# A vision layer on eight cores: 1/deviation from 1/variance, and the residual added in two one-pass parts

**Profiler page.** One profiled execution on the slowest core, in us unless ns is written; L12 is line 12 of the kernel. 1 busy time (PEld: TensorE's weight loads), 2 busy tenths in 40 slices (PEclk: granted clock), 3 DMA queues, 4 the chain that ended last, 5 costly groups with the idle time before them and its releaser, 6 DMA issues.

```text
span 59.7 us, 1249 instructions; the slowest of 8 cores (58.6 to 59.7 us)
## 1 busy us (share of the span) xinstructions
PE 50.5 (85%) x426; PEld 35.3 (59%) x426; DVE 41.2 (69%) x126; ACT 35.2 (59%) x91; POOL 24.4 (41%) x37
## 2 busy tenths in 40 slices
PE   0999598997999967989999999999999684999500
PEld 0333368994846427969798868674766523498200
DVE  3406699999703998997898698785614496559750
ACT  5303249416456872679898995945532889399110
POOL 6940039999995600000030815999200000029100
PEclk9999999999999999999999999999999999999999
DMA  0698999999830000000000000000000000000003
GB/s 0 143 312 134 359 268 309 343 288 328 280 137 0 0 0 11 11 0 0 0 0 0 0 0 0 0 0 11 0 0 0 0 0 0 0 0 0 0 31 101
DMA packets 1157, 4.58 MB, mean 77 GB/s; under 512 B 128, under 2 KB 384, under 8 KB 1024
## 3 DMA queue, kind: packets, MB, share of 16 engines
q1 hardware_dynamic: 1152, 4.51, 25.8%
HBM read 4.32 MB, written 0.20 MB: 76 GB/s over the span
## 4 chain that ended last, share of the span: by engine, by line
PE 51%; DVE 23%; DMA 11%; issue 5%; ACT 5%; SPq 1%; DVEq 1%
DMA low<-in_low 11%; PE ps L509 7%; DVE ps L841 6%; PE ps L499 6%; PE ps L467 5%; PE ps L527 4%; PE ps L477 3%; PE ps L599 2%; DVE stats L895 2%; PE ps L349 2%; ACT gel L796 2%; PE ps L542 2%; DVE qg L1044 2%; DVE pick_row L827 2%; PE ps L404 1%
## 5 line engine op out<-in xcount | busy, mean ns | idle before, releaser
L349 PE MATMUL ps<-busy 128*128 128x512 bf16 x37 | 11.5, 451 | 1.7 <-DVE busy L817 1.5
L981 DVE TENSOR_REDUCE shift<-ps 128x2 fp32r<-128x512 f32 x12 | 7.7, 683 | 0.3 <-PE ps L499 0.3
L349 PEld LDWEIGHTS ps<-busy 128*128 128x128 bf16 x37 | 4.0, 113 | 6.2 <-issue 2.7
L775 ACT ACTIVATE prob<-ps 128x512 f32<-128x512 f32 x11 | 6.0, 595 | 2.5 <-PE ps L509 2.2
L339 POOL TENSOR_SCALAR gel<-gel,scal 128x256 int8<-128x256 f32 x2 | 2.1, 1052 | 11.1 <-ACT gel L796 11.1
L361 PEld LDWEIGHTS ps<-xp,pick_row 128*128 128x128 bf16 x126 | 5.4, 98 | 2.0 <-DVE xp L851 1.2
L361 PE MATMUL ps<-xp,pick_row 128*128 128x96 bf16 x126 | 5.7, 206 | 0.9 <-DVE xp L851 0.6
L841 DVE COPY_PREDICATED ps<-upper,ps 128x96 f32<-128x96 int32 (+4 forms) x24 | 6.2, 320 | 0.1
L321 POOL TENSOR_TENSOR V<-V,qkv 128x192 f32<-128x192 f32 x2 | 1.2, 594 | 12.0 <-ACT V L652 12.0
L294 POOL TENSOR_SCALAR pick_row<-low,early 128x512 bf16<-128x512 uint8 x2 | 3.8, 1890 | 4.5 <-DVE low L824 4.5
L499 PE MATMUL ps<-KK,Q 128*128 128x256 f32 x24 | 4.4, 302 | 0.3 <-ACT KK L652 0.3
(11 more groups left out here) (169 smaller groups left out, 117.0 us busy)
## 6 DMA issues: line engine op xcount, KB each, us to landing
ffn<-in_ffn SPq DMA_DIRECT2D x1, 1344.0 KB, 14.3
tok<-in_tok SPq DMA_DIRECT2D x1, 865.0 KB, 8.8
qkv<-in_qkv SPq DMA_DIRECT2D x1, 674.0 KB, 10.4
low<-in_low SPq DMA_DIRECT2D x1, 512.0 KB, 6.3
early<-in_cst SPq DMA_DIRECT2D x1, 432.0 KB, 4.1
owt<-in_owt SPq DMA_DIRECT2D x1, 388.0 KB, 14.6
out<-yb SPq DMA_DIRECT2D x2, 96.0 KB, 1.7
```

Source lines behind the costliest of these rows:

```text
L349: mm(ps[:, bank, :], busy[:, 0:P], busy[:], start=True, stop=True)
L775: ins = nc.scalar.activation(prob[:, n % 8], i, ACT.Exp, scale=DH ** -0.5)
L981: free(v.tensor_reduce(shift[:, s % 2, :, c], i.rearrange("p (t k) -> p t k", t=TT), axis=AX.X, op=ALU.max, negate=True), "rows", s, j)
```

**Starting point.**

| | us |
|---|---|
| time, median of 3 runs | 61.53 (61.51 to 61.88) |
| the profiled execution | 61.55 |
| its span (slowest core, core 3) | 59.7 |
| PE busy in the span | 50.5 (85%), 426 instructions |
| DVE busy | 41.2 (69%), 126 |
| ACT busy | 35.2 (59%), 91 |
| POOL busy | 24.4 (41%), 37 |

**Reference program.**

```python
h = tokens(x)                                # 256 tokens of 192 features per image
n = (h - mean(h)) / sqrt(var(h) + 1e-5)
h = h + softmax(q(n) @ k(n).T / 4) @ v(n) @ Wo + bo       # 12 heads of 16
n = (h - mean(h)) / sqrt(var(h) + 1e-5)
u = fake_quant(gelu(n @ W1q + b1), s_gelu)   # W1q, W2q: weights rounded to int8 steps
h = h + fake_quant(u @ W2q + b2, s_out)
```

**Patch.** In `layer_norm` VectorE now makes one reciprocal over both columns, of -2 times the variance (with epsilon), and with it the Newton step and the scaled root; before, it made the reciprocal of each deviation. In the second norm the factor of the scaling is a new element C_N of `scal`. GpSimd splits `hidb` into two fp32r parts. The residual goes into `outs` as two fp32r products per tile, after the last weighing, and the first product with Wo is made per tile, the second tile's behind the turn of the last heads.

```diff
+            pool.wait_ge(hidb_ready, 1)
+            gp.tensor_copy(hbh[:], hidb[:]).then_inc(hidb_ready, 1)
+            pool.wait_ge(hidb_ready, 2)
+            gp.tensor_tensor(hbl[:], hidb[:], hbh[:].bitcast(F32), ALU.subtract).then_inc(hidb_ready, 1)
...
-            def project_out(c, rows):
-                for t in range(TT):
-                    last = mm(outs[t], oT[0:rows, c, t * P:(t + 1) * P], owt[0:rows, O_WO + c * D:O_WO + (c + 1) * D],
-                              start=False, stop=(c == 1))
-                    if c == 1:
-                        filled(last, "out", t)
+            def residual_in(t):
+                mm(outs[t], id_r[:], hbh[:, t, :], start=True, stop=False)
+                mm(outs[t], id_r[:], hbl[:, t, :], start=False, stop=False)
+
+            def project_out(c, rows, t):
+                last = mm(outs[t], oT[0:rows, c, t * P:(t + 1) * P], owt[0:rows, O_WO + c * D:O_WO + (c + 1) * D],
+                          start=False, stop=(c == 1))
+                if c == 1:
+                    filled(last, "out", t)
 
             turn(1)
-            outs = [claim("out", t)[:, 0:D] for t in range(TT)]
-            pe.wait_ge(hidb_ready, 1)
-            mm(outs[0], ident, hidb[:, 0, :], start=True, stop=False)
             weigh_last()
             read(pe, "o", 1)
             heads_turned("oTA", 0, P)
-            mm(outs[1], ident, hidb[:, 1, :], start=True, stop=False)
+            outs = [claim("out", t)[:, 0:D] for t in range(TT)]
+            pe.wait_ge(hidb_ready, 3)
+            residual_in(0)
             turn(2)
+            residual_in(1)
             read(pe, "oTA")
-            project_out(0, P)
+            project_out(0, P, 0)
             read(pe, "o", 2)
             heads_turned("oTD", 1, E)
+            project_out(0, P, 1)
             read(pe, "oTD")
             pe.wait_ge(heads_zero, 1)
-            project_out(1, P)
+            for t in range(TT):
+                project_out(1, P, t)
...
                 dve.wait_ge(mv_ready, (norm + 1) * TT)
-                v.tensor_scalar(minus_half[:], mv[:, :, 1], EPS, -0.5, ALU.add, ALU.mult).then_inc(half_ready, 1)
+                v.tensor_scalar(twice[:], mv[:, :, 1], EPS, -2.0, ALU.add, ALU.mult).then_inc(half_ready, 1)
+                dve.wait_ge(half_ready, norm + 1)
+                v.reciprocal(root[:], twice[:]).then_inc(root_ready, 1)
+                dve.wait_ge(root_ready, norm + 1)
                 for t in range(TT):
                     dve.wait_ge(std_ready, norm * TT + t + 1)
-                    v.reciprocal(root[:, t:t + 1], std[:, t:t + 1]).then_inc(root_ready, 1)
-                dve.wait_ge(half_ready, norm + 1)
+                    s, r = std[:, t:t + 1], root[:, t:t + 1]
+                    v.scalar_tensor_tensor(newton[:, t:t + 1], s, r, s, ALU.mult, ALU.mult).then_inc(newton_ready, 1)
+                    v.tensor_scalar(scaled[:, t:t + 1], s, r, scal[:, C_N:C_N + 1] if norm else -2.0, ALU.mult,
+                                    ALU.mult).then_inc(newton_ready, 1)
                 for t in range(TT):
-                    dve.wait_ge(root_ready, norm * TT + t + 1)
-                    r = root[:, t:t + 1]
-                    if norm:
-                        v.tensor_tensor(scaled[:, t:t + 1], r, scal[:, SC1:SC1 + 1], ALU.mult)
-                    v.scalar_tensor_tensor(newton[:, t:t + 1], r, minus_half[:, t:t + 1], r, ALU.mult,
-                                           ALU.mult).then_inc(newton_ready, 1)
-                roots = scaled if norm else root
-                for t in range(TT):
-                    dve.wait_ge(newton_ready, norm * TT + t + 1)
-                    v.scalar_tensor_tensor(rstd[:, t:t + 1], newton[:, t:t + 1], 1.5, roots[:, t:t + 1], ALU.add,
+                    dve.wait_ge(newton_ready, 2 * (norm * TT + t + 1))
+                    v.scalar_tensor_tensor(rstd[:, t:t + 1], newton[:, t:t + 1], 1.5, scaled[:, t:t + 1], ALU.add,
                                            ALU.mult).then_inc(rstd_ready, 1)
...
+            v.tensor_scalar(scal[:, C_N:C_N + 1], scal[:, SC1:SC1 + 1], -2.0, None, ALU.mult).then_inc(factor_ready, 1)
+            dve.wait_ge(factor_ready, 1)
```

More of the change, by code:

```diff
@@ L110, in vit_layer @@
         hidb = sb("hidb", [P, TT, D])
+        hbh, hbl = sb("hbh", [P, TT, D], F32R), sb("hbl", [P, TT, D], F32R)
         xn = sb("xn", [P, TT, D])
         stats, mv = sb("stats", [P, TT, 6]), sb("mv", [P, TT, 2])
-        std, root, scaled, rstd, newton, minus_half = (sb(n, [P, TT]) for n in (
-            "std", "root", "scaled", "rstd", "newton", "minus_half"))
+        std, root, scaled, rstd, newton, twice = (sb(n, [P, TT]) for n in (
+            "std", "root", "scaled", "rstd", "newton", "twice"))
         whA, wlA, whD, wlD = (sb(n, [P, 3 * D], F32R) for n in ("whA", "wlA", "whD", "wlD"))
@@ L133, in vit_layer @@
         ones = sb("ones", [P, P])
-        scal = sb("scal", [P, 13])
-        S_GELU, S_OUT, I_GELU, I_OUT, MAX1, MAX2, SC1, SC2, INV1, INV2, C2, CS, IC = range(13)
+        scal = sb("scal", [P, 14])
+        S_GELU, S_OUT, I_GELU, I_OUT, MAX1, MAX2, SC1, SC2, INV1, INV2, C2, CS, IC, C_N = range(14)
         bs = sb("bs", [P, D])
@@ L233, in vit_layer @@
         std_ready, half_ready, root_ready = sem("deviations_ready"), sem("half_variances_ready"), sem("roots_ready")
+        factor_ready = sem("factor_of_second_norm")
         newton_ready, rstd_ready = sem("newton_steps_ready"), sem("inverse_deviations_ready")
```

**Outcome.** Change in run time: +1.8%.

The changed kernel takes 62.79 us (median of 5 executions, 62.6 to 65.56) where the kernel before takes 61.62 us beside it (61.51 to 61.88). The fast executions alone, without the one of 65.56 us, give a ratio of 1.0179, 95% interval 1.0136 to 1.0222, or 1.10 us more. It became slower.

What follows compares the result with a forecast made beforehand. The prediction took a chain through three engines, not TensorE alone, to bound the end of attention. It summed 61.53 - 0.35 (rework) + 0.25 (norms) to about 61.45 us, range 60.95 to 61.9.

Steps and rivals of the forecast that it cites:

- -0.35 us for the rework: End of attention: residual product moved behind the last weighing, a column tile behind the last turn, filling TensorE's waits; 0.35 us off.
- +0.25 us for the norms: First norm, on the way to the projections: 0.25 us lost after what falls away; second norm about even.
- The first residual product holds the last weighing back, so 0.35 us come off.: End of attention: L608 delays the last weighing by about 0.33 us; moving it and one column tile takes 0.35 us off.
- A chain through three engines bounds the end of attention.: End of attention: turns wait for ScalarE's copy and VectorE's product, so not TensorE alone bounds; 0.35 us gained, not 0.6.
- The first norm loses 0.25 us.: First norm: single reciprocal moves 0.17 us behind the delayed tensor, two more column operations cost 0.15 to 0.25; loss 0.25 us.
- 0.17 us before what falls away: First norm: the single reciprocal needs the delayed tensor, so 0.17 us moves behind it.
- The second norm is about even.: Second norm: one reciprocal leaves and two scalings stay, so the time is about even.
- The way to a slower kernel that was named,: Attention loop: added GpSimd passes hold up VectorE's small operations, giving 62.2 us; chance of slower by over 1% 0.09.

**Why the prediction was wrong.**

The forecast was 61.45 us, no change within 1%, with a range up to 61.9 us; the kernel took 62.79 us. The main cause is the new form of the two norms: with the norms changed alone the stages from the first statistics to the last output grew by 0.71 us (38.31 to 39.02), as much as in the whole change (0.72 us), and with the rework of TensorE's order alone the time was 0.9994 of before. The forecast added up -0.35 us for the rework and +0.25 us for the norms; measured, the rework is worth nothing and the norms cost 0.71 us, and some 0.4 us more come on top, in part by TensorE's clock.

- **The first residual product holds the last weighing back, so 0.35 us come off.** This step failed; the gain is zero. The product had filled a wait. The weighing (the products of the last exponentials with V) cannot finish until ScalarE has made those exponentials: it ended 0.83 us behind them before, and 0.82 us after the change. Without the product ahead of it, it began earlier and took 1.53 us in place of 1.20 us. The chain of waits gave the 1.13 us of the weighing and the 0.33 us of the product to TensorE, and I read them as work; I never set the weighing's end beside the end of the exponentials that it reads.
- **A chain through three engines bounds the end of attention.** That held: from the last exponentials to the turn of the last heads it is 3.08 us, and was 3.09 us. I had left the head of that chain, ScalarE's exponentials, out of it.
- **The first norm loses 0.25 us.** This term was too small: it lost 0.54 us, the chain's part and a pause that was in no term. The chain to the first normalised tile grew by 0.31 us (2.26 to 2.57 us from the first statistics). About 0.24 us of it are the two operations more on columns of one value per partition; they enter every 0.13 us. Only some 0.06 us are the single reciprocal, for which I had counted 0.17 us before what falls away: I took the old reciprocals to be made in the wait for GpSimd, but they too came out behind the delayed tensor, the second 0.12 us after it (20.57 and 20.45). So the chain alone came near the 0.25 us. The delayed tensor takes 0.68 us beside GpSimd's subtraction, ending 0.03 us after it, and 0.17 us in the second norm, where GpSimd is idle. As a rule behind that wait, the Trainium skill, "SBUF — State Buffer", "Who interferes with whom", says that a VectorE `tensor_scalar` in a two-port mode and a GpSimd instruction exclude each other for the whole instruction. The trace agrees: the instruction ends only behind the subtraction.
- **The other 0.23 us of the first norm** were in no term. The second of the two normalised tiles starts 0.52 us after the first in place of 0.29 us. One VectorE instruction more at the start of the kernel before, with the old norms, brought the same pause and 1.0042 of its time; twenty more in the changed kernel took it away. So it is the change's count of instructions, one more ahead of this place, and not its arithmetic. In the traces an 8 KB packet of the instruction queue moves with it: it starts 0.65 us after the second tile in the changed kernel, 0.63 us after the instruction behind that tile in the kernel before, and already at about 17 us, in VectorE's wait ahead of the first statistics, with the twenty more (medians of eight cores). The Trainium skill, "Runtime: NRT & Kernel Launch", "Instruction fetch mechanics", says that each engine's instructions are refilled in blocks and that crossing a block's end costs a little, mostly hidden. The packet fits such a crossing, but it starts only after the pause, and no run here shows what the sequencer does in it.
- **The second norm is about even.** It lost 0.17 us. One reciprocal left, but the scaling became an operation whose two factors are columns, which takes 0.27 us in place of 0.16 us, and it stands twice on the chain.
- **The clock** was in no term either. The longer stages explain 0.72 of the 1.10 us. Those 0.17 us of the second norm also lengthen TensorE's idle time ahead of the second norm's transposes, from 0.95 to 1.12 us, behind six filler products that nobody reads and that keep TensorE busy. In the kernel before, with one filler less and nothing else changed, that idle time was 1.17 us; 16 of 104 cores (eight in each of 13 executions) fell to a mean clock of 0.97 where the kernel before had none of 128, and the time of the slowest core rose by 0.51 us. Over the executions with six fillers whose cores are listed, 19 of 152 cores had that mean clock in the three kernels with the new norms (five of 40 in the changed kernel), and one of 488 in the three with the old ones. The traces of two kernels with the new second norm show the fall itself: 3.41 us at 1.2 GHz in place of 2.4 GHz in the feed-forward part, 0.94 to 1.05 us lost on that core. With a filler added to the changed kernel the time was 1.0121 of before (1.0063 to 1.0178); that fits 0.72 us, but it doesn't part from 1.0179 by its interval, and one of the changed kernel's shortest executions, 62.6 us, was without such a core. So the fall is shown to come with a longer idle time; that it makes up all of the remaining 0.4 us is not.
- **The way to a slower kernel that was named,** GpSimd's added passes holding up VectorE in the attention loop, did not happen: the stretch with that loop takes 24.95 us before, after and in each part alone, and on core 6 GpSimd is idle for 0.32 us behind the added passes before its next scales come.

**What to carry to other kernels.**

An instruction's length on the chain of waits is work only if nothing it reads comes in while it runs: set its end beside the ends of its inputs before you take time off what stands ahead of it. On columns of one element, count the operations on the chain and their forms: here a product of two columns delayed the next operation by 0.07 us, and a `tensor_scalar` whose two factors are columns delayed it by 0.19 us. Put the fewest of them behind a tensor that waits for another engine. When VectorE gets slower ahead of TensorE, the fillers that keep TensorE's clock must be counted anew.

**What the hardware showed that was not expected.**

- One memset of a single column, far ahead in time in which VectorE waits for loads, cost a kernel 0.23 us in its first norm (0.67 to 0.90 us for a pair of instructions, on all eight cores), and twenty of them in another kernel gave as much back.
- On eight cores a fall of one core's clock sets the time: 0.22 us more idle time of TensorE (0.95 to 1.17 us), with no stage longer in the traced execution, cost 0.51 us in the median; in 10 of 13 executions at least one core had the lower mean clock.
